# A graph layer with gated messages: order of the node additions, of one bias wait, and of the final normalisation

### What does this kernel compute?

```python
def gated_mlp(e):                       # e: 400000 edges x 64
    h = silu(silu(e @ W1 + b1) @ W2 + b2)
    g = sigmoid(silu(e @ G1 + g1) @ G2 + g2)
    return h * g
summed = segment_sum(gated_mlp(edge_attr), dst, 12500)   # dst is sorted
y = x + (x + summed)                    # x: 12500 nodes x 64
out = (y - mean(y)) / sqrt(var(y) + 1e-5)
```

### What does the change do?

Four things are changed. In the beginning, TensorE waits for the bias rows and ones ahead of the second chunk's second layer and not ahead of the first's; the first chunk's biases come from a VectorE copy. In each turn, GpSimd adds the node features ahead of the first chunk's sums and not after the second chunk's; the first block of node features is loaded in the beginning, and the loads of the later blocks stay where they were in the sync engine's order. Ahead of the folds there are two warming matmuls and not four, issued after the last staging copy. In the normalisation the square roots and reciprocals are taken for two groups in one instruction.

```diff
@@ sync engine
             load_x(0, 3)
+            load_nodes(0)
             for j in range(1, 3):
                 for s in range(SLOTS):
                     sp.wait_ge(first_done, (j - 1) * SLOTS + s + 1)
                     load_x(j, s)
-                wait(sp, x_added, j - 1)
-                load_nodes(j - 1)
+                if j > 1:
+                    sp.wait_ge(x_added, j - 1)
+                    load_nodes(j - 1)
@@ GpSimd, add_nodes(b) and add(b, s)
-                pool.wait_ge(sums_added, b * (2 * BODY) + 4)
+                wait(pool, sums_added, b * (2 * BODY))
                 pool.tensor_tensor(sums[0:D, cols], sums[0:D, cols], x_t[:, :], ALU.add).then_inc(x_added, 1)
             def add(b, s):
                 c = b * BODY + s
+                if s == 0:
+                    add_nodes(b)
                 at = window_starts(c)
                 pool.wait_ge(sums_staged, c + 1)
                 for h in range(2):
-                    if s == 2 and h == 0:
+                    if s == 0 and h == 0:
                         pool.wait_ge(x_added, b + 1)
...
-                if s == 1:
-                    add_nodes(b)
@@ ScalarE, final part
-                if f:
-                    cols = slice((f - 1) * FINAL, f * FINAL)
+                if f and f % 2 == 0:
+                    cols = slice((f - 2) * FINAL, f * FINAL)
                     act.wait_ge(summed, f)
                     act.activation(stat[:, 1, cols], stat[:, 0, cols], ACT.Sqrt, ...).then_inc(std_ready, 1)
@@ VectorE, final part
-                if f:
-                    inverse(f - 1)
+                if f and f % 2 == 0:
+                    inverse(f // 2 - 1)      # reciprocals of groups f-2 and f-1
+                    direct(f - 1)            # normalises group f-1
@@ TensorE, begin()
                         if c == 2:
+                            pe.wait_ge(w2_in, 16)
+                            pe.wait_ge(biased, 1)
+                        if c == 3:
                             pe.wait_ge(bias_ones_ready, 5)
                             pe.wait_ge(bias_step, 8)
-                            pe.wait_ge(w2_in, 16)
-                            pe.wait_ge(biased, 1)
                         pe.wait_ge(hidden_ready, c - 1)
                         second(c - 2, second_done)
@@ TensorE, finish()
                 pe.wait_ge(chunk_outside_ready, 1)
-                keep_warm(4)
+                pe.wait_ge(sums_staged, CHUNKS)
+                keep_warm(2)
```

More of the change, by code:

```diff
@@ L32 @@
 assert FINALS * FINAL == BLOCKS and CHUNKS % BODY == 0 and CHUNKS <= HALF
-assert BLOCKS == CHUNKS // BODY
+assert BLOCKS == CHUNKS // BODY and FINALS % 2 == 0 and DIRECT == 2
 def build(nc, x_nodes, x_edges, dst_firsts, dst_tiles, first_weights, second_weights, b_first, b_second, out):
@@ L358, in _ @@
                 if not is_direct(f):
-                    pool.wait_ge(rstd_ready, f + 1)
+                    pool.wait_ge(rstd_ready, f // 2 + 1)
                     pool.wait_ge(y_copied, copies(f))
@@ L563, in variance, with inverse, direct @@
                 dve.tensor_reduce(stat[:, 0, cols], sq[f % 2][:, :, :], AX.X, ALU.add).then_inc(summed, 1)
-            def inverse(f):
-                cols = slice(f * FINAL, (f + 1) * FINAL)
-                dve.wait_ge(std_ready, f + 1)
+            def inverse(n):
+                cols = slice(2 * n * FINAL, (2 * n + 2) * FINAL)
+                dve.wait_ge(std_ready, n + 1)
                 dve.reciprocal(stat[:, 2, cols], stat[:, 1, cols]).then_inc(rstd_ready, 1)
-                if is_direct(f):
-                    dve.wait_ge(rstd_ready, f + 1)
-                    norm(dve, f, folded(f).rearrange("p (b d) -> p b d", d=D), direct_normed)
+            def direct(f):
+                dve.wait_ge(rstd_ready, f // 2 + 1)
+                norm(dve, f, folded(f).rearrange("p (b d) -> p b d", d=D), direct_normed)
             for f in range(FINALS + 1):
```

### What did one profiled run look like?

How to read it: one execution, slowest core, us unless ns; L and a number is a source line. 1 busy time by engine, 2 the same in 40 slices (tenths; PEclk the granted TensorE clock), 3 DMA queues, 4 the chain that set the end, 5 groups by cost and what they waited for, 6 DMA issues and landing times.

```text
span 978.5 us, 99765 instructions
## 1 busy us (share of the span) xinstructions
PE 962.2 (98%) x41957; PEld 735.8 (75%) x41958; DVE 838.8 (86%) x1710; ACT 835.1 (85%) x1216; POOL 369.0 (38%) x1017
## 2 busy tenths in 40 slices
PE   7999999999999999999999999999999999999996
PEld 4777777777777777777777777777777777777775
DVE  5788888888888888888888888888888888888885
ACT  4888888888888888888888888888888888888885
POOL 7333333333333333333333333333333333333333
PEclk9999999999999999999999999999999999999998
DMA  4344444444344444444344444444444444444423
GB/s 127 102 113 113 120 115 112 114 116 118 111 113 113 118 116 113 114 115 119 112 113 112 116 118 114 113 114 119 114 113 111 116 117 116 113 113 117 116 60 135
DMA packets 81169, 111.41 MB, mean 114 GB/s; under 512 B 22529, under 2 KB 30977, under 8 KB 81154
## 3 DMA queue, kind: packets, MB, share of 16 engines
q1 hardware_dynamic: 80578, 111.03, 41.0%
q10 hardware_dynamic: 576, 0.16, 0.1%
HBM read 107.95 MB, written 3.21 MB: 114 GB/s over the span
## 4 chain that ended last, share of the span: by engine, by line
PE 96%; DVE 1%; POOL 1%; issue 1%; ACT 0%; POOLq 0%; ACTq 0%
PE p_second L625 38%; PE p_first L606 36%; PE p_first L637 18%; PE p_second L617 4%; DVE stat L563 1%; DVE y L199 0%; POOL sums L286 0%; PE p_first L584 0%; DVE stat L568 0%; PE p_second L721 0%; ACT sq L409 0%; POOL bias_rows L303 0%; POOL bias_ones L280 0%; DVE chunk_outside L515 0%; DVE most_outside L516 0%
## 5 line engine op out<-in xcount | busy, mean ns | idle before, releaser
L336 POOL TENSOR_TENSOR sums<-sums,staged 128x48 f32 x784 | 267.0, 341 | 567.1 <-DVE staged L463 500.2
L625 PE MATMUL p_second<-w2g,hidden 64*64 64x64 f32 x25088 | 452.2, 219 | 4.6 <-issue 2.6
L625 PEld LDWEIGHTS p_second<-w2g,hidden 64*64 64x64 f32 x25088 | 441.5, 135 | 12.5 <-issue 6.3
L374 ACT ACTIVATE hidden<-p_first,b1g 128x1024 f32<-128x1024 f32 x392 | 438.6, 1119 | 4.8 <-PE p_first L606 4.8
L606 PE MATMUL p_first<-x_in,w1g 64*64 64x512 f32 x3136 | 426.7, 601 | 0.4 <-issue 0.3
L637 PEld LDWEIGHTS p_first<-onehot,msg 64*64 64x64 f32 x12544 | 262.7, 134 | 212.4 <-issue 204.9
L378 ACT ACTIVATE silu<-p_second 128x512 f32<-128x512 f32 x392 | 234.1, 597 | 125.2 <-PE p_second L625 125.2
L431 DVE SCALAR_TENSOR_TENSOR msg<-gate,silu 128x512 f32<-128x512 f32 x392 | 271.2, 692 | 77.5 <-ACT gate L379 65.9
L637 PE MATMUL p_first<-onehot,msg 64*64 64x48 f32 x12544 | 260.8, 217 | 1.2 <-issue 1.0
L424 DVE TENSOR_TENSOR onehot<-iota,rel 128x384 f32<-128x384 f32 x392 | 248.3, 633 | 14.5
L436 DVE COPY p_second<-bias_two 128x1024 f32<-128x1024 f32 x196 | 238.5, 1217 | 0.0
(11 more groups left out here) (56 smaller groups left out, 87.3 us busy)
## 6 DMA issues: line engine op xcount, KB each, us to landing
x_in<-x_edges SPq DMA_DIRECT2D x392, 256.0 KB, 2.7
x_t<-x_nodes SPq DMA_DIRECT2D x98, 32.0 KB, 2.5
out<-y SPq DMA_DIRECT2D x14, 224.0 KB, 2.6
dst_t<-dst_tiles SPq DMA_DIRECT2D x98, 16.0 KB, 2.1
dst_first<-dst_firsts SPq DMA_DIRECT2D x2, 98.0 KB, 3.3
w1g<-w_first ACTq DMA_DIRECT2D x1, 64.0 KB, 3.3
bias_two<-b_second ACTq DMA_DIRECT2D x1, 64.0 KB, 4.0
w2g<-w_second ACTq DMA_DIRECT2D x1, 32.0 KB, 3.6
```

What stands on the lines that cost most here:

```text
L336: pool.tensor_tensor(sums[:, bass.ds(at[h], WINDOW)], sums[:, bass.ds(at[h], WINDOW)], staged[s % 2][:, h, :], ALU.add).then_inc(sums_adde ...
L374: act.activation(hidden[s % 2][:, :, :], p_first[s % 2][:, :, :], ACT.Silu, bias=b1g1[:, 0:1])\
L625: last = pe.matmul(p_second[s % 2][D * h:D * h + D, o, t, :], hidden[s % 2][rows, h, edges], w2g2[rows, :], start=False, stop=True, skip_g ...
```

### What were the times without the change?

| | |
|---|---|
| time, median of 3 runs | 980.12 us (980.04 to 980.87) |
| profiled execution: its own time | 980.61 us |
| profiled execution: span | 978.5 us |
| TensorE matmul busy | 962.2 us (98%) |
| VectorE busy | 838.8 us (86%) |
| ScalarE busy | 835.1 us (85%) |
| GpSimd busy | 369.0 us (38%) |
| mean granted TensorE clock | 0.993 |
| chain that ended last | TensorE 96%, VectorE 1%, GpSimd 1%, issue 1% |

### What happened to the run time?

Slower: a run takes 0.81% more time than it did.

The changed kernel takes 987.92 us (median of 6 runs, 986.16 to 989.02) beside 980.08 us of the kernel before on the same chip: a ratio of 1.0081, 95% interval 1.0066 to 1.0095. It is slower, by 7.8 us. The profiled execution spans 985.6 us, 7.1 us more than the 978.5 us of before.

The account below looks back on a forecast made before the run. TensorE, busy for 98% of the span, was taken to bound the loop. 980.1 us less 2 (beginning), less 1.5 (end), plus 26 (loop) gave about 1002 us, with a range of 977 to 1014.

Parts of the forecast that it names:

- a turn pays because the load was not moved: Loop: the node block's load stays at its old place, so the first chunk's sums now stand behind its landing.
- The chain from the load's issue: Loop: block issued at 508.87 us lands 2.6 us later; scaling 0.39, gap 0.27, addition 0.47, then sums, ending at 513.96.
- the third chunk's staging copy, which needs the first chunk's buffer, is about 0.4 us late: Loop: the copy began at 513.59 us before and now starts about 0.4 us late; TensorE's next first layer waits for it.
- TensorE has 0.1 to 0.2 us in hand there: Loop, TensorE's next first layer: this reserve leaves 0.27 us lost in each of about 95 turns.
- the beginning gives 2 us: Beginning: a shorter wait for the bias rows, about 1.5 us, and perhaps less slow clock: about 2 us less.
- the end gives 1.5 us: End: 1.1 us of node work leaves the path ahead of the last sums, paired roots save more: 1.5 us less.
- The way to the other side: Loop: lateness absorbed by TensorE's queue, or block lands 0.4 us sooner: 976.6 us; chance of faster by over 0.2% 0.22.
- the loop's term: Loop: 0.27 us lost in each of about 95 turns, 26 us more, not won back by later turns.

### Why the prediction had the side and not the size

The main cause of the slowdown is one wait: with the node addition ahead of the turn's first sums, GpSimd idles until the block has landed that the sync engine issues only when that chunk's turn begins. The wait sums to 269 us on GpSimd, makes the third chunk's staging copy 0.26 us late and the turn 0.105 us longer. With the load moved about two chunks earlier and the order kept, the kernel took 981.49 us in place of 987.92; with the order undone and the rest of the change kept 980.38; with the order alone put into the kernel before 988.95.

- **That a turn pays because the load was not moved.** Right: the two moves, of the load and of the order, show it. The chain from the load's issue was also right in its parts: the scaling started 2.59 us after the issue (2.60 forecast), the first half of the first chunk's sums 4.19 us after it (4.19 forecast).
- **That the third chunk's staging copy, which needs the first chunk's buffer, is about 0.4 us late.** Too much: it was 0.23 us late in the turn that was read and 0.26 in the mean. The forecast took the first half of the sums at 0.45 us, from a place where it overlapped VectorE's work; in its new place it took 0.28 us in that turn (0.34 in the mean).
- **That TensorE has 0.1 to 0.2 us in hand there, so that 0.27 us is lost each turn, 26 us in all.** This is the step that failed: a turn loses 0.105 us, 9.6 us over the 92 turns between the copies of chunk 12 and chunk 380. The loss was reckoned as the lateness less a reserve, the time that TensorE has in hand. Of the 0.165 us by which it was too large, 0.14 lie in the lateness (0.26 us and not 0.4), and so mainly in the first half of the sums that was put too long. The reserve came out near the forecast, 0.155 us where about 0.13 was taken off, but partly by luck, as it lay elsewhere: only about 0.05 us was in hand at TensorE's first layer behind the late copy, and the first layers of the next three chunks made another 0.10 good. Lateness and reserve were of one size, so their difference could not be had from sums that are off by 0.1 us, and it counts nearly a hundred times. With the node block's load issued behind the destinations' load, the third copy came another 0.19 us late, the turn took 0.187 us longer and the kernel 1005.56 us: lateness beyond the reserve is paid in full, as the prediction had it.
- **That the beginning gives 2 us.** Right: 2.38 us, with the bias wait shortened from 1.92 us idle to 0.62 and the low clock gone with it. With the order of the additions undone it gave 1.83 us, and the order alone put into the kernel before gave 0.70, so some of it came with that order.
- **That the end gives 1.5 us.** It gave 0.11 us (1.58 - 1.33 - 0.36). The node work did leave the path ahead of the folds, 1.33 us, and the part from the first fold on became 0.36 us shorter, at a full clock. But the copies of the last eleven chunks took 1.58 us more: the third copy of the turn before the last came 0.48 us later after the one ahead of it, and the last three copies together 1.06 us. A stop of TensorE of 0.64 us, marked "issue", ends at 959.24 us, among these last chunks; the cause was not found.
- **The way to the other side**, that the late copy is absorbed and the time is 976.6 us, did not come: 0.155 of 0.26 us was made good, and the turn still lost. Even without any loss in the loop that time was not reached: the kernel with all but the order took 980.38 us. In its profiled run the part from the first fold on took 1.7 us more than before, with its folds at half clock, and its node work still stood ahead of the last sums.

The prediction's sum with measured sizes is -2.4 + 9.6 - 0.1 = +7.1 us, as between the spans of the two profiled runs. The whole forecast of +22 us was too large by the loop's term, 26 us for 9.6; the end's term, 1.4 us too favourable, hid a little of that.

Of the load's duration, the page DMA: Bandwidth & Descriptors of the Trainium skill (Anatomy of one DMA) puts the fixed cost of a transfer at about 2.0 us, whatever its size, for transfers that GpSimd issues. Here, issued by the sync engine, the 16 KB of destinations landed in a median of 2.0 us and the 32 KB block in 2.4, somewhat longer. The same page of the Trainium skill (Rules for kernel authors) advises to issue a DMA early and to wait on it late. The load about two chunks earlier agrees: 6.4 us of the 7.8 came back.

Open: why the kernel with the order kept and the load two chunks earlier is still 1.2 us above before (ratio 1.0016) although its profiled run spans 978.0 us. In that run its turns cost 3.7 us more over the 92, its beginning gives 2.9 and the rest, from the copy of chunk 380 on, 1.2; its median run is 1.7 us longer than its profiled one, and no trace shows where.

### What carries over to other kernels?

When an operation is moved ahead in an engine's order, look at what it waits for at its new place: here a load that had landed 1.1 us ahead of its use at the old place made GpSimd wait 2.9 us at the new one, and had to be moved along. Where lateness and reserve in a loop are of one size, forecast the difference with a wide range, and take durations from the neighbours that an operation will have, not from those that it had. Warming matmuls and the wait that they bridge belong together: in the trace with two in place of four and the wait kept, TensorE idled 0.81 us and folded at half clock.

### What did the runs show of the hardware that was not expected?

The same fold code got different clocks. In the kernel with the old order and two warming matmuls, these ran at 0.50, 0.81 us of idle time followed, the clock stayed at 0.50 for the next 4 us, and 112 fold matmuls took 5.58 us. In the changed kernel, from its timeline, the folds follow the warming matmuls at once, after a wait of 0.90 us ahead of these:

```profile
964.54 0.59 PE L589 MATMUL p_first<-warm_rows 128*128 128x512 bf16 x2 [0.90 <-DVE staged L466]
...
965.07 3.69 PE L728 MATMUL p_second<-fold,sums 128*64 128x64 f32 x112
```

There the clock was 1.00 from the warming matmuls on, and the same 112 matmuls took 3.69 us, 1.89 us less. The kernel with the later load has the same code here and a shorter wait ahead of its warming matmuls, 0.61 us; its folds too followed at once, and yet it got a clock of 0.68 over about the first 4 us of them (4.66 us for the 112 matmuls). So the idle time just before does not settle the clock, and this gain is not sure. Each of these is one profiled run.

When the node block's load was issued about 0.5 us later, behind the destinations' load, the scaling that waits for it came 0.26 us later: the 32 KB block took 2.2 us in the median where it had taken 2.4, behind a 16 KB transfer and further from the 256 KB of edges. Which of the two did it was not tested.
